# A graph network's encoder, moved into the loop that counts edges per destination node

### Which function is being tuned?

```python
deg = segment_sum(ones(row.shape[0]), col, num_segments=n)     # edges per destination
dis = where(deg > 0, rsqrt(maximum(deg, 1.0)), 0.0)
norm = dis[row] * dis[col]
h = relu(x @ W_enc + b_enc)                                    # the encoder
h = (h - bn_mean) * rsqrt(bn_var + BN_EPS) * bn_gamma + bn_beta
h = gcn_conv(h, row, col, norm, W1, b1, n)                     # m = norm * (h @ W)[row], summed by col
...
```

### What does the change do?

The encoder is no longer a dense stage. It becomes 14 calls of `enc_step`, 13 of them put between the histogram's matmuls after units 9, 16, 23 and so on to 93, and one after the last unit. A call transposes two tiles (the last one tile) into the left half of PSUM bank 7 and multiplies the two tiles of the call before into the right half; ScalarE then copies the left half and takes the relu of the right half, and hands the bank back. The histogram's loop on TensorE, which was a hardware loop, is written out unit by unit. ScalarE's square roots come after the encoder, VectorE waits for the encoder on a semaphore of its own at the same place as before, and TensorE's wait for the loads of X and the weights moves from behind the histogram to the first call.

```diff
+ENC_STEPS = [(c, min(2, NT - c)) for c in range(0, NT, 2)]
...
-            v.wait_ge(z_free_act, tiles_done_act("enc"))
+            v.wait_ge(enc_done_act, len(ENC_STEPS) + 1)
...
+            n_enc = len(ENC_STEPS)
+            for m in range(n_enc + 1):
+                act.wait_ge(enc_done_pe, m + 1)
+                if m < n_enc:
+                    w = ENC_STEPS[m][1] * P
+                    ins = act.copy(PTc[:, m % 2, 0:w], ps[:, 7, 0:w])
+                if m:
+                    c, w = ENC_STEPS[m - 1]
+                    ins = act.activation(T[:, c:c + w, :].rearrange("p t f -> p (t f)"), ps[:, 7, 2 * P:(2 + w) * P],
+                                         ACT.Relu)
+                ins.then_inc(enc_done_act, 1)
             root_of()
-            stage("enc")
...
-            by_bank(hist_unit)
+            def enc_step(m):
+                pe.wait_ge(enc_done_act, m) if m else pe.wait_ge(loaded, LOADED[0] * 16)
+                if m < len(ENC_STEPS):
+                    c, w = ENC_STEPS[m]
+                    for i in range(w):
+                        ins = pe.transpose(ps[:, 7, i * P:(i + 1) * P], X[:, c + i, :], ident)
+                if m:
+                    for i in range(ENC_STEPS[m - 1][1]):
+                        to = ps[:, 7, (2 + i) * P:(3 + i) * P]
+                        mm(to, PTc[:, (m - 1) % 2, i * P:(i + 1) * P], W[:, 0, :], start=True, stop=False)
+                        ins = mm(to, ones[0:1, :], bias[:, 0, :], start=False, stop=True)
+                ins.then_inc(enc_done_pe, 1)
+
+            for u in range(NU):
+                hist_unit(u // UB, u % UB * USTEP, u % 3, u, None)
+                m, off = divmod(u - 9, 7)
+                if off == 0 and 0 <= m < len(ENC_STEPS):
+                    enc_step(m)
+            enc_step(len(ENC_STEPS))
...
-            pe.wait_ge(loaded, LOADED[0] * 16)
+            pe.wait_ge(enc_done_act, len(ENC_STEPS) + 1)
...
-            stage("enc", lambda k: turn(k, X))
```

More of the change, by code:

```diff
@@ L92, in dense_items @@
     out = []
-    for st, who in (("enc", "act"), ("gcn1", "act"), ("gcn2", "dve"), ("self", "dve")):
+    for st, who in (("gcn1", "act"), ("gcn2", "dve"), ("self", "dve")):
         out += [(st, c, w, who) for c, w in CHUNKS]
@@ L224, in quick_program @@
         ptr_ready = sem("ptr_ready")
+        enc_done_pe = sem("enc_done_pe")
+        enc_done_act = sem("enc_done_act")
         ptr_go = sem("ptr_go")
@@ L341, in chunk_base @@
             return 3 * NSG + (l - 1) * len(CHUNKS)
-        def tiles_done_act(st):
-            return sum(item_count[s] for s in STAGES[:STAGES.index(st) + 1] if items[first_item[s]][3] == "act")
         LOADED = [0]
@@ L1003, in take @@
                 scale = {"gcn1": DISSQ}.get(st, DIS2SQ)
[L1004 to L1007, removed]
+                if st == "last":
+                    act.activation(T[:, c:c + w, :].rearrange("p t f -> p (t f)"), z_bank(k)[:, 0:w * P],
+                                   ACT.Copy).then_inc(z_free_act, 1)
                 else:
@@ L1264, in product @@
                     nodes = slice((c + i) * P, (c + i + 1) * P)
-                    wi = {"enc": 0, "gcn1": 1, "gcn2": 2, "neigh": 3, "self": 10, "last": 9}.get(st)
+                    wi = {"gcn1": 1, "gcn2": 2, "neigh": 3, "self": 10, "last": 9}.get(st)
                     if wi is None:
@@ L1269, in product @@
                     ins = mm(to, rows_in, W[:, wi, :], start=True, stop=alone)
-                    if st in ("enc", "self"):
-                        ins = mm(to, ones[0:1, :], bias[:, 0 if st == "enc" else 3, :], start=False, stop=True)
+                    if st == "self":
+                        ins = mm(to, ones[0:1, :], bias[:, 3, :], start=False, stop=True)
                     elif st in ("gcn1", "gcn2"):
```

### Where does the old version spend its time?

One profiled execution on the slowest core, in us unless ns is written; L12 is line 12 of the kernel. 1 busy time (PEld: TensorE's weight loads), 2 busy tenths in 40 slices (PEclk: granted clock), 3 DMA queues, 4 the chain that ended last, 5 costly groups with the idle time before them and its releaser, 6 DMA issues.

```text
span 3080.4 us, 61431 instructions
## 1 busy us (share of the span) xinstructions
PE 2458.4 (80%) x23968; PEld 1845.4 (60%) x23968; DVE 1377.0 (45%) x2743; ACT 654.1 (21%) x1485; POOL 820.3 (27%) x837
## 2 busy tenths in 40 slices
PE   6838889988688887999999999776676677777764
PEld 4636654445577777964554554466566666676663
DVE  8488864685798997960000010222222222222224
ACT  0124447200577775001111110100000000000000
POOL 0300000000000000000000000077777777777773
PEclk8555569997688898999999999756655655555565
DMA  3200000255000000110000000122221222221221
GB/s 89 43 28 0 0 14 1 87 180 94 3 4 4 4 4 7 55 30 1 1 1 1 1 1 1 30 58 57 57 57 56 57 57 58 57 59 56 58 57 44
DMA packets 98830, 113.20 MB, mean 37 GB/s; under 512 B 35812, under 2 KB 70153, under 8 KB 98395
## 3 DMA queue, kind: packets, MB, share of 16 engines
q0 software_dynamic: 27056, 56.28, 6.8%
q1 hardware_dynamic: 71598, 54.25, 6.5%
HBM read 104.84 MB, written 7.27 MB: 36 GB/s over the span
## 4 chain that ended last, share of the span: by engine, by line
PE 45%; POOL 23%; issue 15%; DVE 12%; DMA 2%; DVEq 1%; ACT 1%; POOLq 0%; SPq 0%; ACTq 0%
POOL quick_big L503 23%; PE quick_ps L1318 22%; PE quick_ps L1447 4%; PE quick_ps L1269 3%; DVE quick_hot_high L865 3%; PE quick_ps L1367 3%; PE quick_ps L1356 3%; PE quick_ps L1391 2%; PE quick_ps L1276 2%; PE quick_ps L1233 2%; DMA quick_big<-quick_low 1%; PE quick_ps L1271 1%; DVE quick_hot_high L708 1%; DVE quick_hot_high L692 1%; PE quick_ps L1274 1%
## 5 line engine op out<-in xcount | busy, mean ns | idle before, releaser
L503 POOL DMA_INDIRECT quick_big<-quick_table,quick_idx x808 | 796.3, 986 | 2088.6 <-DVE quick_idx L945 1842.7
L1485 PE MATMUL quick_ps<-quick_big 128*128 128x128 f32 x1616 | 401.7, 427 | 307.2 <-DVE quick_big L957 271.4
L1485 PEld LDWEIGHTS quick_ps<-quick_big 128*128 128x128 f32 x1616 | 344.1, 315 | 364.5 <-DVE quick_big L957 299.3
L1318 PE MATMUL quick_ps<-quick_A,quick_T 128*128 128x512 fp8e4 (+1 forms) x2625 | 540.5, 362 | 15.6 <-DVE quick_T L737 15.6
L1318 PEld LDWEIGHTS quick_ps<-quick_A,quick_T 128*128 128x128 bf16 x2625 | 226.5, 100 | 270.6 <-issue 42.1
L1491 PEld LDWEIGHTS quick_ps<-quick_big 128*128 128x128 f32 x1616 | 344.2, 322 | 0.0
L1491 PE MATMUL quick_ps<-quick_big 128*128 128x76 f32 x1616 | 343.2, 404 | 0.0
L953 DVE COPY quick_idx<-quick_src_e 128x8 int32 (+1 forms) x98 | 16.9, 173 | 589.6 <-DMA quick_big<-quick_table,quick_idx 589.6
L957 DVE TENSOR_TENSOR quick_big<-quick_big,quick_ps 128x512 f32<-128x512 f32 x202 | 138.9, 688 | 236.1 <-PE quick_ps L1485 217.8
L1186 ACT COPY quick_big<-quick_ps 128x128 f32<-128x128 f32 x101 | 26.8, 265 | 1017.9 <-PE quick_ps L1479 1017.9
L578 DVE TENSOR_TENSOR quick_big<-quick_const,quick_rel_e 128x608 f32<-128x608 f32 (+1 forms) x303 | 230.6, 787 | 1.9 <-PE quick_ps L1233 1.4
(11 more groups left out here) (196 smaller groups left out, 2416.8 us busy)
## 6 DMA issues: line engine op xcount, KB each, us to landing
quick_big<-quick_low SPq DMA_DIRECT2D x101, 256.0 KB, 3.8
quick_big<-quick_table,quick_idx POOLq DMA_INDIRECT x808, 2.5
quick_big<-in_edge_attr_dram SPq DMA_DIRECT2D x200, 64.0 KB, 1.7
quick_wlist<-quick_big SPq DMA_DIRECT2D x1, 2080.0 KB, 6.9
quick_T<-quick_wlist SPq DMA_DIRECT2D x1, 2080.0 KB, 16.2
quick_table<-quick_T SPq DMA_DIRECT2D x6, 256.0 KB, 2.2
out_dram<-quick_X SPq DMA_DIRECT2D x1, 1536.0 KB
quick_big<-in_dst_dram SPq DMA_DIRECT2D x2, 402.5 KB
```

Of the source, the lines that this page charges most:

```text
L503: pool.indirect_dma_start(out=out_of(r, t), out_offset=None, in_=table[:, :], in_offset=bass.IndirectOffsetOnAxis(ap=idx[:, r, t:t + 1], a ...
L1318: ins = mm(p_bank(k)[:, 0:wide_n], parts[:, j, part, :], A8[:, j, c * P:c * P + wide_n], start=(j == 0 and part == 0), stop=(j == NT - 1 a ...
L1485: ins = mm(ps[:, 7, t * P:(t + 1) * P], ea_t[:, r, :], EWB[:, 4 * h + t, :], start=True, stop=True)
```

### How long did it take before?

| What | Value |
|---|---|
| time, median of 3 (lowest to highest) | 3073.54 us (3073.0 to 3074.63) |
| profiled execution, its own time | 3082.72 us |
| profiled execution, span | 3080.4 us |
| TensorE busy | 2458.4 us (80%) |
| VectorE busy | 1377.0 us (45%) |
| ScalarE busy | 654.1 us (21%) |
| GpSimd busy | 820.3 us (27%) |
| granted TensorE clock, mean of the span | 0.74 |

### Faster or slower?

Change in run time: +0.82%.

| What | before | after |
|---|---|---|
| time, median (lowest to highest) | 3074.09 us (3073.0 to 3078.96) | 3099.62 us (3094.4 to 3107.23) |
| ratio to before, 95% interval | 1 | 1.0082 (1.0058 to 1.0106) |
| profiled execution, span | 3080.4 us | 3104.6 us |
| list step on VectorE starts | 173.79 us | 177.06 us |
| weighted-sum stage, first to last one-hot of VectorE | 419.1 us | 444.1 us |

The account below looks back on a forecast made before the run. VectorE was taken to set the end, pacing the histogram and then waiting 34.58 us for the encoder. 21.8 us gained less 12.5 lost gave about 9 us won: 3065 us, between 3051 and 3081.

Parts of the forecast that it names:

- the sum: Whole kernel: 21.8 us gained at the list step less 12.5 us lost in the histogram, about 9 us won.
- The step that failed in the sum: VectorE's list step: DMA traffic for the gathers ends at about 152 us, so VectorE gets there about 21.8 us earlier.
- The histogram's price: Histogram: encoder work on TensorE stretches it by 12.5 us, 10.5 for seven slow steps of 13 and 2 for the first.
- seven steps of 1.5 us at half clock: Histogram: seven units and a step need 6.4 us on TensorE against VectorE's 4.9; seven slow steps add 10.5 us.
- 2 us of loads: First encoder step in the histogram: it waits for loads that may still be landing, 2 us.
- The other way that it weighed: Histogram: clock 0.50 throughout, tails not overlapping, 13 steps add 43 us against 22; about 3095 us. Slower by over 0.2%: 0.16.

### Why was the prediction wrong?

It forecast 3065 us, about 9 us won: the list step, VectorE's first instruction on the gathered lists, was to gain 21.8 us and lose 12.5 to a longer histogram. Measured were 25 us lost. About 25 us of the miss lie in a later stage that the sum put at nothing, and about 12.6 at the list step, which came 3.3 us late in place of 9.3 early.

- **Main cause, a term that the sum put at nothing: where the code of a later loop lies.** Writing the histogram out made TensorE's program 1163 instructions longer ahead of the hardware loop of the second layer's weighted sums. That loop's body (3567 instructions) is fetched again at each turn, in packets of 16 KB or 256 instructions. By the compiled program its first instruction came to lie 103 instructions before the end of a packet, where it had 242 before, and at each jump back TensorE stopped a second time, for about 2.1 us, until about 1.5 us after the next packet had landed. The turn grew from 67.7 to 73.8 us and the stage from 419.1 to 444.1. Shown from both sides: with 117 idle instructions that put the place back, the changed kernel's excess fell from 0.82% to 0.25% and the stage to 424.4 us; with 139 that made the same misplacement in the kernel before, that kernel became 0.52% slower (0.36 to 0.69) and its stage 438.1 us. The prediction read the diff for what each engine does, and took the written-out loop as free. The second stop itself is a third of the 6.1 us per turn; the first stop's growth of 0.6 us on average, float32 products that take 1.7 us more (31.5 against 29.8) and longer waits for VectorE are the rest, and how they follow from the stop was not tried one by one. The Trainium skill, page "Runtime: NRT & Kernel Launch", section "Instruction fetch mechanics", states that instructions come in blocks of 16 KiB with 256 instructions each, and that a taken branch whose target lies outside the two blocks in hand forces a fetch; the trace agrees, with 3.0 to 3.3 us at each jump back in the kernel before.

- **The step that failed in the sum: that the gathered lists would be there at about 152 us, apart from the longer histogram, so that the list step could come 21.8 us sooner.** That was the landing time of gathers issued beside an idle VectorE, at 0.95 us each. Once VectorE no longer waits, it runs six instructions of 3.49 us just then, and the first six gathers take 3.1 to 4.4 us, each ending 0.8 to 1.0 us after one of them. The 25 gathers took 38.3 us instead of 23.8, a term of 14.5 us that the sum lacked; they also began 10.7 us later, behind the longer histogram, which the sum had. The lists came at 177 us, and the step 3.3 us later than before instead of 9 us sooner. With VectorE kept idle until the lists were in, the 25 gathers took 23.8 us again. The Trainium skill, page "SBUF — State Buffer", section "Who interferes with whom", states that a VectorE instruction with two inputs in SBUF contends with a GpSimd instruction that reads SBUF; the trace agrees, one gather per VectorE instruction with two such inputs. The same section reports a probe in which `tensor_tensor`, the kind of these six instructions, did not stall DMA; here it did, and the measurement decides. That SBUF's ports are the reason was not tested: no run varied the inputs of those instructions.

- **The histogram's price was right in size by luck, and wrong in make.** Forecast were 12.5 us for the pieces of encoder work (steps) between the histogram's units: seven steps of 1.5 us at half clock, none at full clock, and 2 us of loads. Measured were 13.0. But VectorE stops about 0.75 us after a step at clock 1.00 too, and 2.58 and 1.31 us after two steps at lower clock. A step of two tiles holds TensorE for about 1.84 us (32.65 to 34.49 us). With the unit ahead of it (0.44 us) and the one behind it (0.33) that is 2.6 us by estimate, and VectorE fills its three buffers in 2.1. The prediction compared the work of seven units with their time, and work that fits on average can still arrive in too large a piece. With one tile per step, the same work and the clock at 1.00 throughout, the stops were gone (68.89 us for 98 units). The wait for loads cost 0.70 us of TensorE at the first step. This profile of the changed kernel shows the clock (from:to, length, busy and matmuls, clock, DMA share, GB/s), below full speed from 50 to 80 us and at full speed behind:

```profile
50.00:60.00 10.00, 9.23 (x116) 0.83 0.00 0
60.00:70.00 10.00, 8.69 (x96) 0.78 0.01 2
70.00:80.00 10.00, 9.05 (x109) 0.71 0.01 2
80.00:90.00 10.00, 8.21 (x116) 1.00 0.01 2
90.00:100.00 10.00, 7.83 (x107) 1.00 0.01 2
```

- **The other way that it weighed, 3095 us, came near the number for another reason.** It wanted the clock at 0.50 throughout the histogram and 43 us of steps there; the histogram cost 13.

Open stay the 8 us (0.25%) by which the changed kernel is slower with its code placed as before. Its profile shows 2.3 us at the list step and 5.3 us in the weighted-sum stage, whose turns take 69.1 us against 67.7. The 5.3 us are no fixed price of that placement: with the same 117 idle instructions the stage took 422.7 us where VectorE also waited for the lists first, and 419.6 with encoder steps of one tile, against 419.1 in the kernel before. Each is one profiled execution, and why they differ was not settled.

### What carries over to other kernels?

A wait that is removed lets its engine run beside something that it used to leave alone: before counting the gain, look at what other engines did during the wait, above all whether GpSimd was issuing gathers. Work put between the units of another loop has to fit the buffers in its largest piece, not only on average. And a change in the length of an engine's program moves all code behind it; where a long loop is fetched anew at each turn, look at the stops marked "issue" at its head, and try a few idle instructions ahead of it before blaming the change itself.

### What did the runs show of the hardware?

139 idle instructions of TensorE, issued in a gap, made an otherwise unchanged kernel 14.7 us slower through a loop some 600 us later, by moving the loop's start from place 14 to place 153 of a packet of 256 instructions, as counted in the compiled program: a second stop of 1.9 to 2.1 us at each jump back, beside the first of 3.2 to 4.5. At each jump back of the kernel before and of the changed one, the transfer of the next packet of code began 0.3 to 0.4 us after the loop had started again; in all eight second stops, four in the changed kernel and four with the 139 idle instructions, TensorE went on 1.4 to 1.6 us after that packet had landed. An indirect DMA that GpSimd issues in 0.95 us took 3.1 to 4.4 us beside VectorE instructions of 3.49 us on 128x3200 float32 elements.
